# Key normalisation in the expert loop, with 32x32 transposes on VectorE and a turn through DRAM

### What is the reference?

```python
x = x + tanh(g_xattn[0]) * L0_xattn(layernorm(x), ctx, Wq, bq, Wk, bk)
x = x + tanh(g_ffn[0])   * L0_ffn(layernorm(x), ...)      # 32 experts, top 8, threshold 0.8
x = x + tanh(g_xattn[1]) * L1_xattn(layernorm(x), ctx, Wq, Wk, Wv, Wo, gq, gk)
x = x + tanh(g_ffn[1])   * L1_ffn(layernorm(x), ...)      # gated, width 704

# L1_xattn: 16 heads of width 128, 1024 tokens in 4 batches of 256
def rmsnorm(x, g):
    return x * rsqrt(mean(square(x), -1) + 1e-5) * g
q = rmsnorm((x @ Wq).reshape(B, Sq, H, D), gq)
k = rmsnorm((ctx @ Wk).reshape(B, Skv, H, D), gk)
scores = einsum('bqhd,bkhd->bhqk', q, k) / sqrt(D)
out = einsum('bhqk,bkhd->bqhd', softmax(scores), v).reshape(B, Sq, H * D) @ Wo
```

### What does the change do?

The squares of the keys move to ScalarE, four 128x128 activations with a sum for each unit (one head, one half of the tokens; 32 units), placed in the expert loop. GpSimd adds the epsilon, takes the power and multiplies the keys there. VectorE transposes the normalised keys in blocks of 32x32, a DMA stores the result in DRAM, and four DMAs bring the blocks back in turned order into `kraw`. In the head steps TensorE's transposes of the keys are gone; VectorE copies the turned keys to the high part and GpSimd takes the low part (two instructions of 128x256), two steps ahead and into two buffers. The gain gq*gk goes into the high and low part of the queries. The output product reads Wv times Wo where it lies, without the two DMAs. The loops of ScalarE, VectorE, GpSimd and SyncE over the experts are written out; that of TensorE is kept. The context's rows are reordered on the host to fit the turned keys' order.

```diff
+            def norm_keys(u):                                    # GpSimd, expert loop
+                pool.wait_ge(k_squared, HTILES * (u + 1))
+                i = u % 4
+                nc.gpsimd.tensor_scalar(kss[i][:], kst[i][:], HD * EPS, 1.0, ALU.add, ALU.mult).then_inc(k_sum_eps, 1)
+                pool.wait_ge(k_sum_eps, u + 1)
+                nc.gpsimd.tensor_tensor(rk[i][:], kss[i][:], mhalf[:, 0:HTILES], ALU.pow).then_inc(k_scaled, 1)
+                pool.wait_ge(k_scaled, u + 1)
+                if u >= 3:
+                    pool.wait_ge(k_blocks, u - 2)
+                nc.gpsimd.tensor_tensor(kn[u % 3][:], key_unit(u), rk[i][:].unsqueeze(2).broadcast_to([P, HTILES, HD]),
+                                        ALU.mult).then_inc(kn_ok, 1)
...
+            def keys_low(N):                                     # GpSimd, head steps
...
+                for b in range(2):
+                    ins = nc.gpsimd.tensor_tensor(lo[:, :, b], turned[:, :, b], hi[:, :, b], ALU.subtract)
...
                 softmax_norm(N, par, 0)
                 if at + 2 <= LAST:
-                    pool.wait_ge(k_turned, N + 2)
-                    norm_keys(*ahead(n, h, 2))
-                if at + 2 <= LAST:
+                    keys_low(N + 2)
                     query_weights_low(N + 2)
...
+            def moe_act(it):                                     # ScalarE, expert loop
+                for h in range(2):
+                    n2 = it * 2 + h
+                    if it:
+                        activate(n2, h, True)
+                    for u in units_at(n2):
+                        key_squares(u, (0, 1))
+                    hidden_high(n2, h, it > 0)
+                    if h == 1 and it + 2 < EXPERT_TILES:
+                        split_high(it + 2, (it + 2) % PARTS, (it + 2) // PARTS, it > 0)
+                    for u in units_at(n2):
+                        key_squares(u, (2, 3))
...
-                act_(qhi[:], bank[2][:], ACT.Copy).then_inc(q_hi, 1)
+                act_(qhi[:], bank[2][:], ACT.Copy, scale=gain[:, 0:1]).then_inc(q_hi, 1)
...
+            def key_blocks(u):                                   # VectorE, expert loop
+                v.wait_ge(kn_ok, u + 1)
+                if u >= 2:
+                    v.wait_ge(k_stored, 16 * (u - 1))
+                V.transpose(kblk[u % 2][:].rearrange("p (c t i) -> p t c i", c=4, t=HTILES),
+                            kn[u % 3][:].rearrange("p t (c j) -> p t c j", c=4)).then_inc(k_blocks, 1)
...
                         hidden(m, n2, h)
-                        if not last and (h == 0 or t == PARTS - 1):
-                            key_sums(m + 1, t + h)
+                        for u in units_at(n2 - BLOCK_LAG):
+                            key_blocks(u)
                         hidden_low(n2, h)
...
                 softmax_recip(N, par, 0)
+                if at + 2 <= LAST:
+                    keys_high(N + 2)
                 if at != LAST:
                     query_low(N + 1)
...
-            def keys_T(N):
-                pe.wait_ge(kn_ok, N + 1)
-                for i in range(HTILES):
-                    ins = tr(bank[3][:, tile_cols(i)], kn[:, i, :], ident[:])
-                ins.then_inc(k_turned, 1)
...
-                pe.wait_ge(ph_ld, 32 * (N + 1))
...
-                    ins = three(mm, bank[o][:], phhi[:, tile_cols(o)], phlo[:, tile_cols(o)], ohi[:], olo[:], first, last)
+                    ins = three(mm, bank[o][:], PHhi[:, n, tile_cols(o)], PHlo[:, n, tile_cols(o)], ohi[:], olo[:], first, last)
...
-                if at != LAST:
-                    keys_T(N + 1)
```

More of the change, by code:

```diff
@@ L55, in flamingo @@
 def flamingo(nc, x_d, ctxn_d, ctxT_d, w0_d, cols_d, tailg_d, tailu_d, gates_d, gw_d, moe_d,
-             wq_d, wk_d, wv_d, wo_d, wff_d, w2t_d, out_d, comb_d):
+             wq_d, wk_d, wv_d, wo_d, wff_d, w2t_d, out_d, comb_d, turn_d):
     ctx = ExitStack()
@@ L107, in flamingo @@
         rstd = place("rstd", [P, TILES])
-        kst = place("kst", [P, 4])
-        kss = place("kss", [P, TILES, HEADS])
-        rk = place("rk", [P, TILES, HEADS])
+        kst = [place(f"kst{i}", [P, HTILES]) for i in range(4)]
+        kss = [place(f"kss{i}", [P, HTILES]) for i in range(4)]
+        rk = [place(f"rk{i}", [P, HTILES]) for i in range(4)]
         asum = place("asum", [P, TILES])
@@ L156, in flamingo @@
         hidlo = [place(f"hidlo{h}", [P, HALF], F32R, at=R + 30720 + 2048 * h) for h in range(2)]
-        ksq = place("ksq", [P, 4 * HD], at=lnat)
-        ksq0 = [place(f"ksq0{c}", [P, 4 * HD], at=lnat + 2048 * c) for c in range(4)]
+        kn = [place(f"kn{i}", [P, HTILES, HD], at=at) for i, at in enumerate((lnat, lnat + 2048, R + 34816))]
+        kblk = [place(f"kblk{i}", [P, HTILES * HD], at=lnat + 4096 + 2048 * i) for i in range(2)]
+        ksq = [place(f"ksq{i}", [P, HD], at=R + 36864 + 512 * i) for i in range(2)]
         wraw = [place(f"wraw{t}", [P, MW], at=R + 37888 + 3072 * t) for t in range(PARTS)]
@@ L174, in flamingo @@
         qsq = put3("qsq", [P, HALF])
-        kn = put3("kn", [P, HTILES, HD])
-        khi = put3("khi", [P, HALF], F32R)
-        klo = put3("klo", [P, HALF], F32R)
+        khi = [put3(f"khi{i}", [P, HALF], F32R) for i in range(2)]
+        klo = [put3(f"klo{i}", [P, HALF], F32R) for i in range(2)]
         Pm = [put3(f"Pm{i}", [P, 2, 2, SEQ]) for i in range(2)]
@@ L248, in flamingo @@
         h_ok = sem("h_ok"); h_hi = sem("h_hi"); h_lo = sem("h_lo"); down = sem("down")
-        k_squared = sem("k_squared"); k_summed = sem("k_summed"); k_sum_eps = sem("k_sum_eps"); k_scaled = sem("k_scaled")
+        k_squared = sem("k_squared"); k_sum_eps = sem("k_sum_eps"); k_scaled = sem("k_scaled")
+        kn_ok = sem("kn_ok"); k_blocks = sem("k_blocks"); k_stored = sem("k_stored"); k_turned = sem("k_turned")
         prod_mm = sem("prod_mm"); prod_hi = sem("prod_hi"); prod_lo = sem("prod_lo")
         ctx_split = sem("ctx_split"); wq_ld = sem("wq_ld"); wq_hi_ok = sem("wq_hi_ok"); wq_lo_ok = sem("wq_lo_ok")
-        ph_ld = sem("ph_ld")
-        kn_ok = sem("kn_ok"); k_turned = sem("k_turned"); k_hi = sem("k_hi"); k_lo = sem("k_lo")
+        k_hi = sem("k_hi"); k_lo = sem("k_lo")
         q_mm = sem("q_mm"); q_hi = sem("q_hi"); q_lo = sem("q_lo"); q_sq = sem("q_sq")
@@ L319, in gate_up_banks, with key_unit, units_at @@
             return (2, None) if k == 2 * FFT + 1 else (4 + 2 * (k % 2), 5 + 2 * (k % 2))
+        KEY_UNITS = 2 * HEADS
+        SLOTS = 2 * (EXPERT_TILES - PARTS)
+        KEY_SLOT = [u * SLOTS // KEY_UNITS for u in range(KEY_UNITS)]
+        BLOCK_LAG = 2
+        def key_unit(u):
+            n, h = u // 2, u % 2
+            return kraw[:, h * HTILES:(h + 1) * HTILES, n * HD:(n + 1) * HD]
+        def units_at(slot):
+            return [u for u in range(KEY_UNITS) if KEY_SLOT[u] == slot]
         PRODUCT_BANKS = (3, 4, 5, 6, 7, 1, 7, 7)
@@ L357, in load_combine, with store_blocks, load_turned @@
                 sp.dma_start(CE[:, bass.ds(m, 1), :].rearrange("p a b -> p (a b)"), src).then_inc(ce_ld, 16)
-            sp.wait_ge(ce0_out, 2)
[L360 to L367, removed]
-                    load_expert_tile(m, t, False)
+            def store_blocks(u):
+                sp.wait_ge(k_blocks, u + 1)
+                sp.dma_start(turn_d[u], kblk[u % 2][:]).then_inc(k_stored, 16)
+            def load_turned(u):
+                sp.wait_ge(k_stored, 16 * (u + 1))
+                blocks = turn_d[u].rearrange("(r j) (c x) -> c j r x", j=32, x=HD)
+                for c in range(4):
+                    sp.dma_start(key_unit(u)[c * 32:(c + 1) * 32], blocks[c]).then_inc(k_turned, 16)
+            sp.wait_ge(ce0_out, 2)
+            for it in range(EXPERT_TILES):
+                m, t = it // PARTS + 1, it % PARTS
+                if m < GROUPS:
+                    if t == 0:
+                        if m > 1:
+                            sp.wait_ge(ce_ld, 16 * (m - 1))
+                        load_combine(m)
+                    load_expert_tile(m, t, False)
+                for slot in (2 * it, 2 * it + 1):
+                    for u in units_at(slot - BLOCK_LAG):
+                        if u:
+                            load_turned(u - 1)
+                        store_blocks(u)
+            load_turned(KEY_UNITS - 1)
             def load_wq(n, N):
@@ L375, in load_wq @@
                 sp.dma_start(wqraw[:], wq_d[:, bass.ts(n, KT * HD)]).then_inc(wq_ld, 16)
[L377 to L382, removed]
             def head_loads(n, h, par, at):
@@ L388, in head_loads @@
                     load_wq(n2, N2)
[L389 to L393, removed]
                 if at == 1:
@@ L406, in _ @@
             all_heads(head_loads)
-            load_ph(HEADS - 1, LAST)
             for i in range(4):
@@ L458, in split_low @@
                 nc.gpsimd.tensor_tensor(wlo[t][:], wraw[t][:], f32(whi[t][:]), ALU.subtract).then_inc(w_lo, 1)
[L460 to L485, removed]
+            def norm_keys(u):
```

(88 more changed lines are left out.)

2 lines of the change are left out of this document (removed).

### What does the profiler show before the change?

One profiled execution on the slowest core, in us unless ns is written; L12 is line 12 of the kernel. 1 busy time (PEld: TensorE's weight loads), 2 busy tenths in 40 slices (PEclk: granted clock), 3 DMA queues, 4 the chain that ended last, 5 costly groups with the idle time before them and its releaser, 6 DMA issues.

```text
span 573.1 us, 9458 instructions
## 1 busy us (share of the span) xinstructions
PE 554.6 (97%) x3085; PEld 469.6 (82%) x3085; DVE 442.6 (77%) x898; ACT 317.7 (55%) x697; POOL 313.3 (55%) x307
## 2 busy tenths in 40 slices
PE   8999999999999999997899999999999999989996
PEld 4778888888888888875799999989999898877884
DVE  3869787887878888667778888877899999846543
ACT  4878424333334333345777777777777677753432
POOL 4463475665756756214766667666678788621000
PEclk9999999999999999998999999999999999999998
DMA  7600422022221210000122221211111111010002
GB/s 249 287 1 10 127 86 90 30 91 67 79 66 53 91 55 0 0 10 19 38 82 84 84 79 65 75 47 57 56 56 57 57 55 47 30 47 9 1 5 69
DMA packets 24866, 35.99 MB, mean 63 GB/s; under 512 B 3100, under 2 KB 20060, under 8 KB 24572
## 3 DMA queue, kind: packets, MB, share of 16 engines
q1 hardware_dynamic: 24380, 35.50, 18.9%
q10 hardware_dynamic: 448, 0.01, 0.0%
HBM read 25.93 MB, written 1.18 MB: 47 GB/s over the span
## 4 chain that ended last, share of the span: by engine, by line
PE 91%; ACT 3%; DVE 3%; issue 1%; DMA 1%; POOL 1%; DVEq 0%; SPq 0%; ACTq 0%
PE bank L278 25%; PE bank L280 25%; PE bank L279 25%; PE bank L1411 5%; PE bank L1385 2%; PE bank L1368 2%; PE bank L1226 1%; PE bank L1347 1%; PE bank L1341 1%; PE bank L1252 1%; DMA ctxT<-in_ctxT 1%; PE bank L1198 1%; ACT kraw L609 1%; PE bank L1204 1%; ACT A L619 0%
## 5 line engine op out<-in xcount | busy, mean ns | idle before, releaser
L670 ACT ACTIVATE hidhi<-hid 128x512 fp32r<-128x512 f32 x48 | 30.3, 632 | 118.9 <-DVE hid L974 112.4
L732 ACT ACTIVATE Pm<-bank,nbias,qsc 128x256 f32<-128x256 f32 x128 | 72.2, 581 | 40.0 <-DVE nbias L1059 40.0
L533 POOL TENSOR_TENSOR Pm<-Pm,prec 128x512 f32<-128x512 f32 x64 | 66.6, 1041 | 44.0 <-DVE nbias L1059 28.2
L458 POOL TENSOR_TENSOR wlo<-wraw,whi 128x768 fp32r<-128x768 f32 x24 | 44.1, 1841 | 66.8 <-ACT whi L676 65.9
L970 DVE TENSOR_TENSOR act<-act,CE 128x512 f32<-128x512 f32 x48 | 66.0, 1375 | 12.8 <-ACT act L664 12.8
L278 PE MATMUL bank<-XThi,wlo 128*128 128x512 f32 x192 | 74.8, 389 | 0.0
L280 PE MATMUL bank<-XTlo,whi 128*128 128x512 f32 x192 | 74.7, 389 | 0.0
L279 PE MATMUL bank<-XThi,whi 128*128 128x512 f32 x192 | 74.7, 389 | 0.0
L1055 DVE TENSOR_REDUCE smax<-bank 128x2 f32<-128x512 f32 x64 | 43.8, 685 | 9.0 <-PE bank L280 8.5
L525 POOL TENSOR_TENSOR qsc<-qss,mhalf 128x4 f32<-128x4 f32 x32 | 33.6, 1050 | 30.7 <-DVE qss L1051 30.5
L978 DVE TENSOR_TENSOR hidlo<-hid,hidhi 128x512 fp32r<-128x512 f32 x48 | 33.1, 690 | 16.1 <-ACT hidhi L670 15.9
(11 more groups left out here) (194 smaller groups left out, 1627.9 us busy)
## 6 DMA issues: line engine op xcount, KB each, us to landing
wraw<-in_moe SPq DMA_DIRECT2D x24, 384.0 KB, 3.0
wqraw<-in_wq SPq DMA_DIRECT2D x32, 128.0 KB, 2.3
phhi<-PHhi SPq DMA_DIRECT2D x32, 128.0 KB, 2.0
phlo<-PHlo SPq DMA_DIRECT2D x32, 128.0 KB, 2.1
CE<-combine SPq DMA_DIRECT2D x7, 512.0 KB
wo<-in_wo SPq DMA_DIRECT2D x1, 2048.0 KB, 13.5
wff<-in_wff SPq DMA_DIRECT2D x10, 192.0 KB, 2.8
x<-in_x SPq DMA_DIRECT2D x2, 512.0 KB, 7.5
```

What stands on the lines that cost most here:

```text
L458: nc.gpsimd.tensor_tensor(wlo[t][:], wraw[t][:], f32(whi[t][:]), ALU.subtract).then_inc(w_lo, 1)
L533: nc.gpsimd.tensor_tensor(pm, pm, prec[par][:, b, :].unsqueeze(2).broadcast_to([P, 2, SEQ]), ALU.mult).then_inc(s_norm, 1)
L732: act_(Pm[par][:, b, i, :], bank[4 + b][:, tile_cols(i, SEQ)], ACT.Exp, bias=nbias[:, b, i:i + 1], scale=qsc[par][:, 2 * b + i:2 * b + i + ...
```

### How long did it take before?

| | us |
|---|---|
| median of three runs | 574.76 |
| profiled execution | 574.91 |
| its span | 573.1 |
| PE busy (97% of the span) | 554.6 |
| PE weight load busy (82%) | 469.6 |
| DVE (VectorE) busy (77%) | 442.6 |
| ACT (ScalarE) busy (55%) | 317.7 |
| POOL (GpSimd) busy (55%) | 313.3 |

### What did the forecast say?

The prediction took TensorE to bound the kernel: 574.8 - 11.5 (key transposes) - 1 (stage between loop and heads) + 5 (waits in heads) + 3 (expert loop) = 570.3 us, with a range of 562 to 581 us.

### What happened to the run time?

New time over old: 1.0087, so slower.

The changed kernel took 579.34 us (median of 11 runs, 578.18 to 581.37), the kernel before beside it 574.47 us. The ratio is 1.0087, with a 95% interval of 1.0072 to 1.0101: the change makes the kernel slower by 0.9%. The profiled executions have spans of 578.4 us and 573.1 us.

The account below looks back on a forecast made before the run.

Parts of the forecast that it names:

- the other stages: Stage between expert loop and heads: the change may gain another 1 us there.
- TensorE is busy and its matmuls follow without a gap: Expert loop and head steps: TensorE bounds the kernel, busy in all 168.00 us, so work leaving its stream saves time.
- the price of the transposes: Head steps: removing the four key transposes saves 0.36 us a step, 11.5 us over 32 steps.
- What the expert loop gives back: Expert loop: squares add 22 us to a chain near TensorE's pace; its reserve hides all but 3 us.
- the squares on ScalarE as the danger: Expert loop: two squares of each unit enter ScalarE's chain, 0.7 us a unit, 22 us for 32 units.
- off that path: Key copies and low parts moving between ScalarE, VectorE and GpSimd, and the DMAs, lie off TensorE's path.
- The prediction's strongest rival: Expert loop: weighting stays 1427 ns, little reserve, some 15 us of squares reach TensorE, near 582 us; slower overall had 0.25.
- What the heads give back: Head steps: new waiting of TensorE, estimated at 0.15 us a step and 5 us in all.
- VectorE's chain of the low parts of queries and probabilities: Head steps: gain and key copy push this chain 0.1 to 0.5 us later, while TensorE comes 0.36 us earlier.

### Why was the prediction wrong?

It was forecast that the kernel would get faster, from 574.8 to 570.3 us; it got slower, to 579.3 us.

**Main cause of the outcome.** The head steps kept almost nothing of the removed work, so what the expert loop paid for the moved work, and for the moved buffers, became the loss. By the profiled executions the forecast was a span 4.5 us shorter, and it is 5.3 us longer. Of these 9.8 us, 4.7 lie in the head steps (1.8 us less instead of 6.5), 3.5 in the expert loop (6.5 us more instead of 3) and 1.6 in the other stages (0.6 us more instead of 1 less).

The loop's 6.5 us have two causes. The even part, 4.5 us, comes from where the buffers lie, not from the moved work: the change's smaller scratch buffers moved the split weights and the hidden buffers by 672 bytes, and the half of an expert tile went from 4.08 to 4.18 us. Moving nothing but these buffers by 32 bytes in the kernel before gave halves of 4.17 to 4.19 us and a time of 580.5 us, ratio 1.0121; giving the changed kernel its 672 bytes back gave halves of 4.08 us. The rest are single late halves, in which VectorE, and behind it TensorE, waits for stores to DRAM. The two hide each other: with the 672 bytes back the late halves grew from 1.7 to 4.9 us, the loop took 201.04 us instead of 202.65, and the kernel was still slower than before, 577.4 us, ratio 1.0069. So the addresses alone do not make the change slower. With the addresses restored and the turn through DRAM left out as well, the loop is 196.19 us, as before, and the kernel 573.9 us, ratio 0.9981: with a loop that costs nothing, what the heads give is worth 0.2%. The price of the late stores differs between executions: at the restored addresses the loop took 201.04, 200.99 and 197.46 us in three kernels with the same loop.

The last stage is 0.8 us longer after the change. With the buffers at the addresses of before it took 63.2 to 63.8 us in six traces, and 63.7 to 64.6 us in four with moved buffers, so the addresses may have a part here too; that is not shown.

**What bounds the kernel.** "TensorE is busy and its matmuls follow without a gap" was right as far as it went, and the price of the transposes too: 0.36 us a step was read from two starts, steps of the first half fell by that, 7.40 to 7.03 us, once the gain was left out of the queries, and with three of four transposes left out of the kernel before it ran 6.2 us faster. What failed was a step that the prediction took without saying so: that the matmuls that stay keep their pace. A busy share near 100% does not show the loss of pace; the 718 instead of 743 matmuls in the same 168 us do.

**What the expert loop gives back.** The prediction had the squares on ScalarE as the danger, 22 us of work of which 3 us (or, in its rival, 15 us) would reach TensorE. This step failed, though the size of the squares was near (two took 0.58 us of ScalarE, 0.7 estimated): with all squares in the loop and no DMA for the turn, not one half was longer than 4.08 us. The chain had reserve for them, and the weighting fell from 1427 to 1164 ns in the kernel in which GpSimd no longer makes the squares. What did reach TensorE was passed over as "off that path": the DMAs. With the 672 bytes back, a store behind a 512 KB load landed after about 9.2 us, VectorE waited 3.27 us for it with the low part of the hidden behind it in its queue, and TensorE 1.50 us. The prediction's strongest rival, 582 us by 15 us of the squares reaching TensorE, had the right direction, but its cause did not act; that its time is near the measured one is luck.

**What the heads give back.** 5 us was forecast, 9.4 us measured (235.4 - 11.2 = 224.2 expected, 233.6 found). The mechanism was the one named, VectorE's chain of the low parts of queries and probabilities, but the term was too small. The gain in the high and low parts of the queries costs 3.1 us of it: leaving it out shortened the steps from 7.18 to 7.03 us. The largest part, 6.0 of the 9.4 us, is in the last 13 steps, most of them with feed-forward weights to split or a block's turn and statistics: they took 100.8 us against 99.4 before (94.7 if all of the 13 x 0.36 us had been kept), and 100.0 without the gain. Even the kernel before with three of four transposes left out saved there only 1.9 of 4.3 us.

There VectorE and GpSimd had no room: a bias of 128x2 took 0.93 us beside GpSimd's 1.00 us split. The Trainium skill (SBUF — State Buffer, SBUF: two separate sides) says that a VectorE instruction with two SBUF inputs and a GpSimd instruction that reads SBUF lock each other out for a whole instruction; this trace agrees, as the bias, 0.16 us in other places, ended with the split, at 425.00 against 424.98. The bias took 0.93 us beside the split before the change too, so it is a reason why these steps had little room, not something that the change brought. Making VectorE's copy of the keys on ScalarE did not help, 233.3 against 233.5 us for all head steps: GpSimd then got the high part later, and VectorE's bias waited 0.30 us for GpSimd. Whether VectorE or GpSimd sets these steps is open.

**The clock.** The second head step took 8.78 us, where 7.22 us was its time before and 7.79 us that in the kernel with the 672 bytes, which had a full clock there. So about 1.0 us of the heads' loss goes with a lowered clock. Busy time and granted clock (the third number from the end) of the changed kernel there:

```profile
280.00:284.00 4.00, 4.00 (x20) 3.76 (x20) 2.94 (x8) 1.70 (x6) 3.39 (x4) 0.57 0.12 33
```

The granted clock was 0.57 over this stretch, so mostly the lower of its two levels, 1.2 GHz, and TensorE had waited 2.30 us for the low part of the queries just before. Before the change it had waited up to 2.0 us at that point and kept 1.00. As the kernel before with its buffers moved by 32 bytes showed such a step too (8.66 us), with nothing moved but buffers, and the changed kernel with the 672 bytes did not, it is not shown to belong to the change.

### What carries over to other kernels?

When an edit changes the size of any buffer, compare the addresses of the operands of TensorE behind it, or the distance of two equal matmuls in both traces: here 672 bytes less cost 2.5% of a stage that was never idle, and the traces of before and after alone would have put it down to the work that was moved. A DMA whose landing frees a buffer of an engine is on the path of all that stands behind it in that engine's queue, and its price is read from the latest landing, behind the largest load of the same queue (about 9.2 us here), not from the median (2.2 us). Work taken from a full engine pays only until the next chain is full, so the slack of that chain at each kind of step, and not the mean, says how much is to be had.

### What did the runs show of the hardware?

- TensorE's pace depends on where the buffers of the loop lie in SBUF, at full clock and with no wait recorded. The same 18 matmuls of 512 columns take 4.08 us at one place and 4.16 to 4.19 us at three others (the buffers 32 bytes up, 672 and 640 bytes down); a move by a multiple of 64 bytes (640) costs as much as the others. Most of it (about 0.08 of the 0.10 us) is in the 12 gate and up matmuls, of whose operands only the split weights had moved, as the stationary ones: the moving tokens (`XThi`, `XTlo`) lie ahead of the scratch buffers. Which distance counts, and whether accesses of the other engines to the moved buffers have a part, is open; no run moved a single buffer.
- It is not the traffic of the DMAs. The kernel before slowed with its buffers moved by 32 bytes at a DMA share of 0.18, and with the 672 bytes and a DMA share of 0.63, against 0.17 in the kernel before, the halves kept 4.08 us. The Trainium skill (SBUF — State Buffer, Who interferes with whom) says that DMA never contends with a compute engine; by that rule no matmul slows, and this row of the kernel with the 672 bytes agrees:

```profile
120.00:136.00 16.00, 16.00 (x72) 13.24 (x71) 12.70 (x16) 9.15 (x35) 11.55 (x12) 1.00 0.63 187
```

- DMAs wait for each other: with the turn through DRAM in the same queue, the loads of the expert weights (384 KB) landed after 8.0 us in the median, 3.0 us before and 3.1 us with the turn left out.
